# The order of squares and maxima around the gated multiply of a feed-forward stage

## The chip, the core and the metric

The kernel runs on one core of a Trainium2 chip. A core has five engines that run side by side, each through its own instructions in the order written, and that wait for each other by semaphores: TensorE (matmuls, PE in the rows), VectorE (DVE), ScalarE (ACT), GpSimd (POOL) and SyncE (SP, which issues transfers). The metric is the time of one execution on the device in microseconds.

## The reference, cut to what matters

The reference is one decoder layer on x of 16 batches of 128 rows by 512: attention, cross attention, and a feed-forward part with quantised activations and ternary weights. Only the last part matters here:

```python
def activation_quant(x):
    scale = 127.0 / jnp.clip(jnp.max(jnp.abs(x), axis=-1, keepdims=True), 1e-05, None)
    return jnp.clip(jnp.round(x * scale), -128, 127) / scale

def bit_linear(x, w, g):
    xn = rms_norm(x, g)                 # x * rsqrt(mean(x*x) + eps) * g
    ...
    return xq @ wq.T                    # quantised xn, ternary w

y = bit_linear(x, gate_w, gate_norm_w)  # 512 -> 2 * 1408
gate, up = jnp.split(y, 2, axis=-1)
h = gate * jax.nn.sigmoid(gate) * up
return bit_linear(h, down_w, down_norm_w)   # 1408 -> 512
...
x = x + _L0_ffn_ref(_layernorm(x, axis=-1), ...)
```

So each row of h needs two statistics before it can be rounded: the mean of its squares and the largest absolute value of h times the norm weights.

## The kernel before, in words

The attention and the cross attention run first, then `setup_ffn` loads the norm weights, and `ffn` runs the feed-forward part for the 16 batches, one tile of 128 rows each. The hidden width of 1408 is cut into three chunks of 512, 512 and 384 columns (`CHUNKS`), numbered c = 0, 1, 2.

For one batch b the work goes like this. VectorE makes xg (rows less their mean, times g1), its largest value and from it the scale; ScalarE rounds (`rows_rounded`, xr), VectorE clips to bf16 (xq), TensorE turns it (T1) and ScalarE copies it out (xqT). TensorE then computes gate and up of each chunk (`gate_up`, banks Gb and Ub, two of each in turn). For each chunk ScalarE applies silu to the gate (`silu_chunk`, L1512), VectorE multiplies it with the up part into h (`hidden`, L1626), GpSimd multiplies h by g2 into hg (`weighted`, L1565), ScalarE sums the squares of h (`squares`, L1521), and VectorE takes the largest absolute value of hg (`hidden_maximum`, L1635, into hparts). When the three chunks are there, `whole_maximum` and `hidden_scale` on VectorE and a power on GpSimd (f_rms, L1587) give the scale hscale, ScalarE rounds (hr), VectorE clips to bf16 (hq), TensorE turns it (T2), ScalarE copies it out (hqT), TensorE runs the down projection into Yf and VectorE adds the result to X (`added`), which a transfer then writes out.

The batches overlap by steps. Each engine has its own function `step(b)`, called for b = -3 to 17, in which it does pieces for several batches: rows for b + 2 and b + 3, the chunks of b, the rounding of b - 1, the result of b - 2. What order an engine does them in is written out by hand in that function, and is the engine's queue: an instruction that waits holds everything behind it. No planner is involved.

The waits that matter: `hidden(b, c)` waits for its silu; `weighted(b, c)` and `squares(b, c)` wait for h of their chunk; `hidden_maximum(b, c)` waits for hg of its chunk (L1637); `first_squares` (hsum) waits for two squares, `mean_square` (hms) for the third; the power on GpSimd waits for hms, `hidden_scale` for the power and for hmax; `gate_up` of a chunk waits for the h that last read its banks.

Of the kernel before, what the change touches and what calls it, by code (L numbers as in the profile page):

```python
# [9 lines left out]
ALU = mybir.AluOpType  # L10
# [938 lines left out]
def real(b):  # L949

    return not isinstance(b, int) or 0 <= b < B
# [454 lines left out]
def ffn(nc, t, out):  # L1406

    with ExitStack() as ctx:
        def sb(name, shape, dt):
            return ctx.enter_context(nc.sbuf_tensor(f"f_{name}", shape, dt))  # L1410

        def sem(name):
            return ctx.enter_context(nc.semaphore(f"f_{name}"))
# [7 lines left out]
        xg, xr, xq = sb("xg", [P, D], F32), sb("xr", [P, D], F32), sb("xq", [P, D], BF16)  # L1421
# [12 lines left out]
        xg_ready, xr_ready, xq_ready = sem("xg_ready"), sem("xr_ready"), sem("xq_ready")  # L1434
# [10 lines left out]
        def wait(eng, signal, count):  # L1445

            if count > 0:
                eng.wait_ge(signal, count)  # L1448

        def steps(step):  # L1450

            for b in range(-3, B + 2):
                step(b)
# [54 lines left out]
        @block.scalar  # L1508
        def _(act):
            act.preload_act_table(ACT.Silu)  # L1510

            def silu_chunk(b, c):  # L1512
                lo, hi = CHUNKS[c]
                n = NC * b + c
                wait(act, gu_full, n + 1)
                wait(act, f1_ready, b + 1)
                wait(act, h_ready, n - 1)
                act.activation(silu[n % 2][:, 0:hi - lo], Gb[n % 2][:, 0:hi - lo], ACT.Silu,  # L1518
                               scale=f1[:, b % 4:b % 4 + 1]).then_inc(silu_ready, 1)

            def squares(b, c):  # L1521
                lo, hi = CHUNKS[c]
                wait(act, h_ready, NC * b + c + 1)
                wait(act, hms_ready, b)
                wait(act, ss_ready, NC * b + c)
                act.activation(sq[:, 0:hi - lo], h[:, lo:hi], ACT.Square, scale=F ** -0.5 / 127.0,
                               accum_out=ss[:, c:c + 1]).then_inc(ss_ready, 1)

            def rows_rounded(b):
                wait(act, ascale_ready, b + 1)  # L1530
                wait(act, xq_ready, b)
                act.activation(xr[:, :], xg[:, :], ACT.Copy, bias=MAGIC, scale=ascale[:, 0:1]).then_inc(xr_ready, 1)

            def hidden_rounded(b):
                wait(act, hscale_ready, b + 1)
                wait(act, hq_ready, b)
                act.activation(hr[:, :], hg[b % 2][:, :], ACT.Copy, bias=MAGIC, scale=hscale[:, 0:1]).then_inc(hr_ready, 1)  # L1537

            def step(b):
                if real(b - 2):  # L1540
                    wait(act, t2_full, b - 1)
                    act.activation(hqT[:, :], T2[:, 0:F], ACT.Copy).then_inc(hqT_ready, 1)  # L1542
                if real(b - 1):
                    squares(b - 1, 2)
                if real(b):
                    silu_chunk(b, 0)
                    squares(b, 0)
                if real(b - 1):
                    hidden_rounded(b - 1)
                if real(b + 2):  # L1550
                    rows_rounded(b + 2)
                if real(b):
                    silu_chunk(b, 1)
                if real(b + 1):
                    wait(act, t1_full, b + 2)
                    act.activation(xqT[(b + 1) % 2][:, :], T1[:, 0:D], ACT.Copy).then_inc(xqT_ready, 1)
                if real(b):
                    silu_chunk(b, 2)
                    squares(b, 1)

            steps(step)

# [34 lines left out]

        @block.vector
        def _(dve):
            def rows_weighted(b):  # L1600
                wait(dve, xr_ready, b)
                dve.scalar_tensor_tensor(out=xg[:, :], in0=t["X"][:, b, :], scalar=t["mv"][:, b, 0:1], in1=t["g1"][:, :],  # L1602
                                         op0=ALU.subtract, op1=ALU.mult).then_inc(xg_ready, 1)

            def rows_scale(b):
                scale = t["scale"][:, b:b + 1]
                wait(dve, xg_ready, b + 1)
                wait(dve, bound_ready, b)
                dve.tensor_reduce(amax[:, :], xg[:, :], AX.X, ALU.max, apply_absolute_value=True).then_inc(amax_ready, 1)  # L1609
                wait(dve, amax_ready, b + 1)  # L1610
                wait(dve, binv_ready, b)
                wait(dve, f1_ready, b)
                dve.tensor_scalar(bound[:, :], amax[:, :], scale, EPS, ALU.mult, ALU.max).then_inc(bound_ready, 1)
                wait(dve, bound_ready, b + 1)
                wait(dve, ascale_ready, b)
                dve.reciprocal(binv[:, :], bound[:, :]).then_inc(binv_ready, 1)
                wait(dve, binv_ready, b + 1)
                wait(dve, xr_ready, b)
                dve.tensor_scalar(ascale[:, :], binv[:, :], scale, 127.0, ALU.mult, ALU.mult).then_inc(ascale_ready, 1)
# [6 lines left out]
            def hidden(b, c):  # L1626
                lo, hi = CHUNKS[c]
                n = NC * b + c
                wait(dve, silu_ready, n + 1)
                wait(dve, ss_ready, NC * (b - 1) + c + 1)  # L1630
                wait(dve, hg_ready, NC * (b - 1) + c + 1)
                dve.scalar_tensor_tensor(out=h[:, lo:hi], in0=Ub[n % 2][:, 0:hi - lo], scalar=f1[:, b % 4:b % 4 + 1],  # L1632
                                         in1=silu[n % 2][:, 0:hi - lo], op0=ALU.mult, op1=ALU.mult).then_inc(h_ready, 1)

            def hidden_maximum(b, c):  # L1635
                lo, hi = CHUNKS[c]
                wait(dve, hg_ready, NC * b + c + 1)  # L1637
                wait(dve, hmax_ready, b)
                dve.tensor_reduce(hparts[:, c:c + 1], hg[b % 2][:, lo:hi], AX.X, ALU.max, apply_absolute_value=True).then_inc(hparts_ready, 1)  # L1639
# [9 lines left out]
                wait(dve, rms_ready, b)  # L1649
                dve.tensor_tensor(hms[:, :], hsum[:, :], ss[:, 2:3], ALU.add).then_inc(hms_ready, 1)  # L1650

            def whole_maximum(b):
                wait(dve, hparts_ready, NC * (b + 1))
                wait(dve, hbound_ready, b)
                dve.tensor_reduce(hmax[:, :], hparts[:, :], AX.X, ALU.max).then_inc(hmax_ready, 1)

            def hidden_scale(b):
                wait(dve, hmax_ready, b + 1)
                wait(dve, rms_ready, b + 1)
                wait(dve, hinv_ready, b)  # L1660
                wait(dve, f2_ready, b)
                dve.tensor_scalar(hbound[:, :], hmax[:, :], rms[:, 0:1], 127.0 * EPS, ALU.mult, ALU.max).then_inc(hbound_ready, 1)
                wait(dve, hbound_ready, b + 1)
                wait(dve, hscale_ready, b)
                dve.reciprocal(hinv[:, :], hbound[:, :]).then_inc(hinv_ready, 1)
                wait(dve, hinv_ready, b + 1)
                wait(dve, hr_ready, b)
                dve.tensor_scalar(hscale[:, :], hinv[:, :], rms[:, 0:1], 127.0, ALU.mult, ALU.mult).then_inc(hscale_ready, 1)

            def hidden_quantised(b):  # L1670
                wait(dve, hr_ready, b + 1)
                wait(dve, t2_full, b)
                dve.tensor_scalar(hq[:, :], hr[:, :], -MAGIC, 127.0, ALU.add, ALU.min).then_inc(hq_ready, 1)
# [7 lines left out]
            def step(b):  # L1681
                if real(b - 1):
                    hidden_maximum(b - 1, 2)
                    whole_maximum(b - 1)
                    mean_square(b - 1)
                if real(b):
                    hidden(b, 0)
                if real(b - 1):
                    hidden_scale(b - 1)
                if real(b + 2):  # L1690
                    rows_scale(b + 2)
                if real(b - 2):
                    added(b - 2)
                if real(b - 1):
                    hidden_quantised(b - 1)
                if real(b):
                    hidden(b, 1)
                if real(b + 2):
                    rows_quantised(b + 2)
                if real(b):  # L1700
                    hidden_maximum(b, 0)
                    hidden(b, 2)
                    hidden_maximum(b, 1)
                    first_squares(b)
                if real(b + 3):
                    rows_weighted(b + 3)

            steps(step)

# [126 lines left out]
```

## Time and profile before

| | us |
|---|---|
| median of three runs | 1161.35 |
| lowest and highest | 1157.71, 1161.45 |
| the profiled execution | 1161.45 |
| its span in the profile | 1159.6 |
| busy in the span: PE, DVE, ACT, POOL | 1031.3, 788.0, 665.4, 601.7 |

The profile shows one execution. Busy times are sums over the whole span, in which the feed-forward stage is only the last part: its first instruction starts at 997.94 us and its last ends near the span's end. So the shares of the whole say little about it, and the rows below are of that stage alone. "TensorE busy" in them includes matmuls whose ends are modelled, so it overstates how full that engine is. A step of `ffn` can be found by an instruction that comes once in a step and batch, such as the reduction of the third chunk (f_hparts<-f_hg over 128x384).

### The profile page before, as it was taken

How to read it: one execution, taken by the hardware profiler on the slowest of the kernel's cores; microseconds unless marked ns; L12 is line 12 of the kernel's file. 1: busy time of each engine (PE TensorE's matmuls, PEld its weight loads, DVE VectorE, ACT ScalarE, POOL GpSimd, SP SyncE). 2: the span in 40 equal slices, each digit the busy share in tenths (PEclk: the TensorE clock that was granted, in tenths of full speed). 3: DMA queues.
4: the chain of work that ended last, by engine and by line, in shares of the span. 5: the costliest groups of instructions: out<-in, count | busy, mean ns of one | idle time of the engine just before them, and what ended most of it. 6: DMA issues, size and time to landing. Idle time of an engine off the chain costs nothing. (4 is left out here: it accounts for less than half of the span.)

```text
span 1159.6 us, 25175 instructions
## 1 busy us (share of the span) xinstructions
PE 1031.3 (89%) x9604; PEld 774.1 (67%) x9604; DVE 788.0 (68%) x1440; ACT 665.4 (57%) x1204; POOL 601.7 (52%) x584
## 2 busy tenths in 40 slices
PE   6688999999999999999965489999999995389996
PEld 5567878888888888888853256667676762144443
DVE  6577767666666566667743377787877664499995
ACT  5645555445445454555652158676777664288885
POOL 3664657656567565766652523444535333355453
PEclk9899999999999999999986699999999996699999
DMA  9143544333243233232561768787877710000000
GB/s 345 45 164 127 215 155 151 116 143 133 86 148 145 74 145 110 109 146 103 218 218 25 163 159 179 190 185 175 184 186 150 156 40 20 34 19 29 37 29 37
DMA packets 51144, 147.67 MB, mean 127 GB/s; under 512 B 10448, under 2 KB 24272, under 8 KB 39760
## 3 DMA queue, kind: packets, MB, share of 16 engines
q1 hardware_dynamic: 42288, 86.93, 28.2%
q0 software_dynamic: 8064, 58.72, 13.7%
q8 instruction: 79, 1.29, 0.5%
q10 hardware_dynamic: 672, 0.40, 0.1%
q14 instruction: 41, 0.34, 0.1%
HBM read 120.46 MB, written 25.17 MB: 126 GB/s over the span
## 5 line engine op out<-in xcount | busy, mean ns | idle before, releaser
L1292 DVE TENSOR_REDUCE mx<-Sm 128x4 f32<-128x768 f32 x128 | 122.5, 957 | 83.5 <-PE Sm L1033 81.3
L282 PE MATMUL Qb<-a_xTh,WqH 128*128 128x256 f32 x512 | 147.4, 288 | 1.1 <-DVE a_vl L800 0.8
L283 PE MATMUL Qb<-a_xTl,WqH 128*128 128x256 f32 x512 | 146.6, 286 | 0.0
L284 PE MATMUL Qb<-a_xTh,WqL 128*128 128x256 f32 x512 | 146.4, 286 | 0.0
L627 POOL TENSOR_TENSOR a_pr<-a_pr_plain,a_ph 128x512 fp32r<-128x512 f32 x64 | 83.4, 1304 | 110.9 <-ACT a_ph L447 110.8
L740 DVE TENSOR_TENSOR a_turned<-Qb,sinS 64x512 f32<-64x512 f32 (+1 forms) x144 | 94.9, 659 | 65.4 <-PE Qb L284 47.9
L1131 ACT ACTIVATE x_ex<-Se 128x768 f32<-128x768 f32 x128 | 103.8, 811 | 59.7 <-PE Se L1033 59.6
L459 ACT ACTIVATE Lb<-Lb 128x512 f32<-128x512 f32 x64 | 37.2, 582 | 173.6 <-PE Ob L354 173.6
L609 POOL TENSOR_TENSOR a_ql<-a_rot,a_qh 128x512 fp32r<-128x512 f32 x64 | 84.1, 1319 | 100.0 <-ACT a_qh L467 99.9
L367 PE MATMUL Yb<-a_WoH,a_oH 128*128 128x512 f32 x256 | 103.9, 406 | 4.3 <-POOL a_oN L605 4.3
L282 PEld LDWEIGHTS Qb<-a_xTh,WqH 128*128 128x128 f32 x512 | 99.9, 195 | 4.9 <-DVE a_vl L800 1.9
L369 PE MATMUL Yb<-a_WoH,a_oN 128*128 128x512 f32 x256 | 102.0, 398 | 0.0
L368 PE MATMUL Yb<-a_WoL,a_oH 128*128 128x512 f32 x256 | 101.7, 397 | 0.0
L283 PEld LDWEIGHTS Qb<-a_xTl,WqH 128*128 128x128 f32 x512 | 99.8, 195 | 2.4
L284 PEld LDWEIGHTS Qb<-a_xTh,WqL 128*128 128x128 f32 x512 | 99.7, 195 | 0.0
L605 POOL TENSOR_TENSOR a_oN<-a_oN_plain,a_oH 128x512 fp32r<-128x512 f32 x64 | 84.5, 1321 | 4.0 <-ACT a_oH L439 4.0
L1569 POOL TENSOR_TENSOR f_hg<-f_h,g 128x512 f32<-128x512 f32 (+1 forms) x48 | 58.4, 1218 | 50.0 <-DVE f_h L1632 49.1
L756 DVE TRANSPOSE_TENSOR_REDUCE a_rmax<-Sb 128x16 f32<-128x512 f32 x64 | 45.6, 713 | 50.6 <-PE Sb L334 50.5
L1025 PE MATMUL Sm<-band,ident_b 128*64 128x256 bf16 x512 | 53.5, 290 | 22.4 <-DMA K<-k_parts 11.3
L636 POOL TENSOR_TENSOR Dg<-ident,a_negm 32x512 fp32r<-32x512 f32 x64 | 66.5, 1040 | 12.8 <-DVE a_negm L763 10.0
L770 DVE TENSOR_TENSOR a_oN_plain<-Ob,a_rl 128x512 f32<-128x512 f32 x64 | 43.7, 683 | 42.9 <-ACT a_rl L463 42.8
L1025 PEld LDWEIGHTS Sm<-band,ident_b 128*64 128x64 bf16 x512 | 18.4, 109 | 81.1 <-issue 42.5
(200 smaller groups left out, 2791.0 us busy)
## 6 DMA issues: line engine op xcount, KB each, us to landing
a_WoH<-wo_parts POOLq DMA_DIRECT2D x28, 1024.0 KB, 5.1
a_WoL<-wo_parts POOLq DMA_DIRECT2D x28, 1024.0 KB, 7.1
K<-k_parts SPq DMA_DIRECT2D x32, 256.0 KB, 7.6
q_parts<-x_qp SPq DMA_DIRECT2D x16, 384.0 KB, 2.9
k_parts<-x_kp SPq DMA_DIRECT2D x16, 384.0 KB, 3.4
Q<-q_parts SPq DMA_DIRECT2D x16, 384.0 KB, 5.3
a_w_stage<-in_gateT SPq DMA_DIRECT2D x8, 704.0 KB, 4.2
x_w_stage<-in_gateT SPq DMA_DIRECT2D x8, 704.0 KB, 5.2
```

What stands on the lines that cost most here:

```text
L282: pe.matmul(out, w_hi(k), xTh[:, k, :], start=(k == 0), stop=False)
L283: pe.matmul(out, w_hi(k), xTl[:, k, :], start=False, stop=False)
L284: mm = pe.matmul(out, w_lo(k), xTh[:, k, :], start=False, stop=(k == KD - 1))
L367: pe.matmul(Yb[s % 2][:, :], high, WoH[u % 2][:, i, :], start=(i == 0), stop=False)
L368: pe.matmul(Yb[s % 2][:, :], high, WoL[u % 2][:, i, :], start=False, stop=False)
L369: mm = pe.matmul(Yb[s % 2][:, :], low, WoH[u % 2][:, i, :], start=False, stop=(i == HG - 1))
L605: pool.tensor_tensor(oL[:, s % 2, :], oN[:, s % 2, :], oH[:, s % 2, :].bitcast(F32), ALU.subtract).then_inc(oL_ready, 1)
L609: pool.tensor_tensor(rot_dst(False, True, par, r), rbuf(par, r)[:, 0:rot_width(r)], rot_dst(True, False, par, r).bitcast(F32), ALU.subtrac ...
L627: pool.tensor_tensor(pl[:, :], pr[:, :], ph[:, :].bitcast(F32), ALU.subtract).then_inc(pl_ready, 1)
L740: dve.tensor_tensor(dst[to:to + hi - lo, 0:width].rearrange("p (j c) -> p j c", c=P), bank[lo:hi, 0:width].rearrange("p (j c) -> p j c", c=P),
L1131: act.activation(ex[:, (PAIRS * b + p) % RING, 4 * hf * WIN:4 * (hf + 1) * WIN].rearrange("p (j c) -> p j c", j=2), Se[:, :, 0:2 * WIN], A ...
L1292: dve.tensor_reduce(mx[:, half, at:at + 4].rearrange("p (j a) -> p j a", j=2), Sm[:, :, 0:2 * WIN].rearrange("p j (a c) -> p j a c", a=2), ...
```

## The change

Only `step` functions of ScalarE and VectorE in `ffn` change, and two helpers of VectorE are merged into others. The same instructions are issued, in another order.

On ScalarE `squares(b, 0)` goes behind `hidden_rounded(b - 1)`, and `squares(b, 1)` ahead of `silu_chunk(b, 2)`. On VectorE `hidden_maximum(b, 0)` goes ahead of `hidden(b, 1)`, `hidden_maximum(b, 1)` ahead of `hidden(b, 2)`, and the reduction over the three parts (hmax) moves from before `hidden(b, 0)` into `hidden_scale`, behind it. `rows_weighted` is written out where it was called.

```diff
@@ scalar
                 if real(b):
                     silu_chunk(b, 0)
-                    squares(b, 0)
                 if real(b - 1):
                     hidden_rounded(b - 1)
+                if real(b):
+                    squares(b, 0)
                 if real(b + 2):
                     rows_rounded(b + 2)
...
                 if real(b):
+                    squares(b, 1)
                     silu_chunk(b, 2)
-                    squares(b, 1)
@@ vector
-            def whole_maximum(b):
+            def hidden_scale(b):
                 wait(dve, hparts_ready, NC * (b + 1))
                 wait(dve, hbound_ready, b)
                 dve.tensor_reduce(hmax[:, :], hparts[:, :], AX.X, ALU.max).then_inc(hmax_ready, 1)
-
-            def hidden_scale(b):
                 wait(dve, hmax_ready, b + 1)
                 wait(dve, rms_ready, b + 1)
...
                 if real(b - 1):
                     hidden_maximum(b - 1, 2)
-                    whole_maximum(b - 1)
                     mean_square(b - 1)
...
                 if real(b):
+                    hidden_maximum(b, 0)
                     hidden(b, 1)
                 if real(b + 2):
                     rows_quantised(b + 2)
                 if real(b):
-                    hidden_maximum(b, 0)
+                    hidden_maximum(b, 1)
                     hidden(b, 2)
-                    hidden_maximum(b, 1)
                     first_squares(b)
```

VectorE in the second half of a steady step, before: f_hq is the clipping of batch b - 1, f_h the multiply of chunk 1 and then 2, f_xq the clipping of rows, f_hparts the maxima, f_xg the rows of b + 3.

```order
L1673 TENSOR_SCALAR f_hq<-f_hr 128x1408
L1632 SCALAR_TENSOR_TENSOR f_h<-Ub1,f_f1,f_silu1 128x512
L1624 TENSOR_SCALAR f_xq<-f_xr 128x512
L1639 TENSOR_REDUCE f_hparts<-f_hg0 128x1
L1632 SCALAR_TENSOR_TENSOR f_h<-Ub0,f_f1,f_silu0 128x384
L1639 TENSOR_REDUCE f_hparts<-f_hg0 128x1
L1644 TENSOR_SCALAR f_hsum<-f_ss 128x1
L1602 SCALAR_TENSOR_TENSOR f_xg<-X,mv,g1 128x512
L1639 TENSOR_REDUCE f_hparts<-f_hg0 128x1
L1655 TENSOR_REDUCE f_hmax<-f_hparts 128x1
L1650 TENSOR_TENSOR f_hms<-f_hsum,f_ss 128x1
L1632 SCALAR_TENSOR_TENSOR f_h<-Ub1,f_f1,f_silu1 128x512
```

The same place after the change:

```order
L1667 TENSOR_SCALAR f_hq<-f_hr 128x1408
L1635 TENSOR_REDUCE f_hparts<-f_hg0 128x1
L1628 SCALAR_TENSOR_TENSOR f_h<-Ub1,f_f1,f_silu1 128x512
L1620 TENSOR_SCALAR f_xq<-f_xr 128x512
L1635 TENSOR_REDUCE f_hparts<-f_hg0 128x1
L1628 SCALAR_TENSOR_TENSOR f_h<-Ub0,f_f1,f_silu0 128x384
L1640 TENSOR_SCALAR f_hsum<-f_ss 128x1
L1700 SCALAR_TENSOR_TENSOR f_xg<-X,mv,g1 128x512
L1635 TENSOR_REDUCE f_hparts<-f_hg0 128x1
L1646 TENSOR_TENSOR f_hms<-f_hsum,f_ss 128x1
L1628 SCALAR_TENSOR_TENSOR f_h<-Ub1,f_f1,f_silu1 128x512
L1651 TENSOR_REDUCE f_hmax<-f_hparts 128x1
```

The first maximum now stands between f_hq and the f_h of chunk 1, and the second between f_xq and the f_h of chunk 2, so that only f_xq stands between the f_h of chunk 1 and the maximum of that chunk.

ScalarE in a steady step, before: f_silu 512 wide is chunk 0, then chunk 1, and 384 wide chunk 2; f_sq are the squares, f_hr and f_xr the roundings, f_hqT and f_xqT the copies.

```order
L1526 ACTIVATE f_sq,f_ss<-f_h 128x384
L1518 ACTIVATE f_silu1<-Gb1,f_f1 128x512
L1526 ACTIVATE f_sq,f_ss<-f_h 128x512
L1537 ACTIVATE f_hr<-f_hg0,f_hscale 128x1408
L1532 ACTIVATE f_xr<-f_xg,f_ascale 128x512
L1518 ACTIVATE f_silu0<-Gb0,f_f1 128x512
L1556 ACTIVATE f_xqT0<-T1 128x512
L1518 ACTIVATE f_silu1<-Gb1,f_f1 128x384
L1526 ACTIVATE f_sq,f_ss<-f_h 128x512
L1542 ACTIVATE f_hqT<-T2 128x1408
```

And after:

```order
L1526 ACTIVATE f_sq,f_ss<-f_h 128x384
L1518 ACTIVATE f_silu1<-Gb1,f_f1 128x512
L1537 ACTIVATE f_hr<-f_hg0,f_hscale 128x1408
L1526 ACTIVATE f_sq,f_ss<-f_h 128x512
L1532 ACTIVATE f_xr<-f_xg,f_ascale 128x512
L1518 ACTIVATE f_silu0<-Gb0,f_f1 128x512
L1557 ACTIVATE f_xqT0<-T1 128x512
L1526 ACTIVATE f_sq,f_ss<-f_h 128x512
L1518 ACTIVATE f_silu1<-Gb1,f_f1 128x384
L1542 ACTIVATE f_hqT<-T2 128x1408
```

The square of chunk 0 now stands behind f_hr, and the square of chunk 1 between f_xqT and the silu of chunk 2.

## Rows read from the trace of the kernel before

**Rows 1.** Windows: ten steps; span, busy PE, PEld, DVE, ACT, POOL, clock, DMA.

```profile
1035.06:1122.04 86.98, 84.92 (x504) 41.41 (x503) 84.42 (x202) 71.97 (x130) 45.52 (x60) 1.00 0.08 31
```

**Rows 2.** Waits, same steps: waiter, what ended it, total us, times, longest.

```profile
POOL f_hg L1569 <- DVE f_h L1632: 26.4, 21, 2.4
ACT f_sq L1526 <- DVE f_h L1632: 16.1, 11, 1.5
```

**Rows 3.** Timeline, one steady step: start, duration, engine, line, operation, out<-in.

```profile
1060.33 0.54 DVE L1639 TENSOR_REDUCE f_hparts<-f_hg 128x1 f32<-128x384 f32 x1
...
1061.14 0.75 DVE L1632 SCALAR_TENSOR_TENSOR f_h<-Ub,f_f,f_silu 128x512 f32<-128x512 f32 x1
...
1061.89 0.21 DVE L1662 TENSOR_SCALAR f_hbound<-f_hmax,f_rms 128x1 f32<-128x1 f32 x1
...
1061.93 0.63 ACT L1526 ACTIVATE f_sq<-f_h 128x512 f32<-128x512 f32 x1 [1.50 <-DVE f_h L1632]
...
1062.33 0.21 DVE L1668 TENSOR_SCALAR f_hscale<-f_hinv,f_rms 128x1 f32<-128x1 f32 x1
...
1062.58 1.47 ACT L1537 ACTIVATE f_hr<-f_hg,f_hscale 128x1408 f32<-128x1408 f32 x1
...
1063.95 0.71 ACT L1532 ACTIVATE f_xr<-f_xg,f_ascale 128x512 f32<-128x512 f32 x1
...
1064.41 0.88 DVE L1673 TENSOR_SCALAR f_hq<-f_hr 128x1408 bf16<-128x1408 f32 x1
...
1064.57 0.67 ACT L1518 ACTIVATE f_silu<-Gb,f_f 128x512 f32<-128x512 f32 x1
...
1065.27 0.75 DVE L1632 SCALAR_TENSOR_TENSOR f_h<-Ub,f_f,f_silu 128x512 f32<-128x512 f32 x1
...
1065.93 0.42 DVE L1624 TENSOR_SCALAR f_xq<-f_xr 128x512 bf16<-128x512 f32 x1
...
1066.10 2.45 POOL L1569 TENSOR_TENSOR f_hg<-f_h,g 128x512 f32<-128x512 f32 x2 [2.44 <-DVE f_h L1632]
...
1066.27 0.68 DVE L1639 TENSOR_REDUCE f_hparts<-f_hg 128x1 f32<-128x512 f32 x1
...
1066.86 0.61 DVE L1632 SCALAR_TENSOR_TENSOR f_h<-Ub,f_f,f_silu 128x384 f32<-128x384 f32 x1
...
1067.52 0.69 DVE L1639 TENSOR_REDUCE f_hparts<-f_hg 128x1 f32<-128x512 f32 x1
...
1068.24 0.86 DVE L1602 SCALAR_TENSOR_TENSOR f_xg<-X,mv,g 128x512 f32<-128x512 f32 x1
...
1069.03 0.54 DVE L1639 TENSOR_REDUCE f_hparts<-f_hg 128x1 f32<-128x384 f32 x1
```

**Rows 4.** Chain of waits: start, duration; the f_hg of chunks 1, 2, 1.

```profile
1066.10 1.39 POOL f_hg L1569
...
1067.55 1.00 POOL f_hg L1569
...
1143.16 1.10 POOL f_hg L1569
```

**Rows 5.** Timeline: the maximum of chunk 2 of batches 0, 2, 12 and 15.

```profile
1016.21 0.54 DVE L1639 TENSOR_REDUCE f_hparts<-f_hg 128x1 f32<-128x384 f32 x1
...
1034.24 0.54 DVE L1639 TENSOR_REDUCE f_hparts<-f_hg 128x1 f32<-128x384 f32 x1
...
1121.22 0.54 DVE L1639 TENSOR_REDUCE f_hparts<-f_hg 128x1 f32<-128x384 f32 x1
...
1145.41 0.55 DVE L1639 TENSOR_REDUCE f_hparts<-f_hg 128x1 f32<-128x384 f32 x1
```

**Rows 6.** Windows at the stage's start and end, columns as in rows 1.

```profile
1022.20:1025.80 3.60, 3.60 (x10) 1.31 (x9) 3.47 (x9) 2.62 (x6) 2.18 (x2) 0.53 0.00 0
...
1140.00:1146.00 6.00, 4.10 (x30) 2.28 (x28) 4.75 (x8) 4.83 (x8) 2.83 (x4) 1.00 0.12 44
...
1152.30:1155.50 3.20, 3.14 (x8) 1.19 (x9) 0.00 (x0) 0.00 (x1) 0.00 (x0) 0.50 0.00 0
```

More of the change, by code:

```diff
@@ L1599, in _ @@
         def _(dve):
[L1600 to L1603, printed above, removed]
             def rows_scale(b):
@@ L1700, in step @@
                 if real(b):
-                    hidden_maximum(b, 0)
+                    hidden_maximum(b, 1)
                     hidden(b, 2)
-                    hidden_maximum(b, 1)
                     first_squares(b)
                 if real(b + 3):
-                    rows_weighted(b + 3)
+                    wait(dve, xr_ready, b + 3)
+                    dve.scalar_tensor_tensor(out=xg[:, :], in0=t["X"][:, b + 3, :], scalar=t["mv"][:, b + 3, 0:1], in1=t["g1"][:, :],
+                                             op0=ALU.subtract, op1=ALU.mult).then_inc(xg_ready, 1)
             steps(step)
```

## The prediction, made before the changed kernel was run

> **What bounds the kernel now.** The change touches only the last stage, the feed-forward network, so I read the trace there. Names are b for the batch of a step, h0, h1, h2 for its three `hidden` multiplies on VectorE, m0, m1, m2 for its three `hidden_maximum` reductions, hg0, hg1, hg2 for GpSimd's three multiplications by g2, and sq0 to sq2 for ScalarE's squares.
>
> First the windows over ten steps in the steady part, the 86.98 us from one m2 (1034.24 + 0.82, so that it starts at h0) to the same place ten steps on: PE 84.92 and VectorE 84.42 busy, ScalarE 71.97, GpSimd 45.52, the clock of TensorE at full (2.4 GHz, granted 1.00) [rows 1]. A step is 8.70 us. Two engines look full, and which of them sets the step has to be read elsewhere. The waits say who is idle: GpSimd sat 26.4 us before its hg, ScalarE 16.1 us before a square, both held by VectorE's h; no row names VectorE as waiting [rows 2]. That is the picture of an engine that never waits and for which the others wait. The one step printed in order of time confirms it: each VectorE row starts within 0.1 us of the end of the one before [rows 3]. So VectorE in its written order is the bound, and any wait put into it is paid in full, sixteen times, unless it lies where VectorE already waits.
>
> The chain of waits names GpSimd's hg as its largest line, but the same rows show why: hg1 takes 1.39 us from 1066.10, to 1067.49 [rows 4], and m1 starts at 1067.52 [rows 3]. Today m1 is reached just in time: hg1's latency is covered by three VectorE instructions that stand between h1 and m1, which are xq, m0 and h2. That is the cover which the change touches.
>
> **The change, part by part.** No instruction is added or removed on any engine, so no work term exists; all is order.
>
> *m0 goes ahead of h1, m1 ahead of h2.* Before, the step splits at three places [rows 3]: from m2 (1060.33) to h1 (1065.27) 4.94 us, from h1 to m1 (1067.52) 2.25 us, from m1 to the next m2 (1069.03) 1.51 us; sum 8.70. After:
> - m2 to h1. m0 now stands in this part. Its hg0 can start at h0's end (1061.14 + 0.75) and takes 1.39 at most, so it is there by 1063.4 and m0 only takes its slot, 1066.27 to 1066.86 = 0.59. The part becomes 4.94 + 0.59 = 5.53. ScalarE must have silu1 by then; see the next edit: 5.6 at the latest.
> - h1 to m1. m1 still waits for hg1. hg1 starts 0.08 after h1's end (1065.27 + 0.75 = 1066.02, 1066.10), lasts 1.39 and releases m1 0.03 later: 2.25 us, exactly as now. Only xq now covers it: VectorE is free again 0.66 + 0.34 = 1.00 us after h1's start, and waits 1.25 us. Before, m0 and h2 filled that time.
> - m1 to m2. Now h2 stands in it, and hg2 behind h2. m1 to h2 takes the 0.59 of a reduction's slot; h2 ends 0.61 later; 0.08 to hg2's start, 1.00 for hg2 [rows 4], 0.03 to the release: 2.31 us. VectorE would have been there after 0.59 + (0.72 − 0.08, h2 being 0.08 shorter than a reduction, and the small sum behind it) + 0.79 (xg's slot) = 2.02, so there is a second wait, of 0.29. Before, hg2 ran right behind hg1 and was ready early.
>
> New step: 5.53 + 2.25 + 2.31 = 10.1 us, 1.40 more than 8.70. The two waits, 1.25 and 0.29, less the small wait for hg1 that m1 has today (0.14: h2 to m1 is 0.66 where the row's duration of 0.61 asks 0.52), give the same 1.40.
>
> *What bounds hg1's price.* The term hangs on hg1's duration while VectorE is idle, which no row shows. From both sides: it cannot be under 1.10, which a 512-wide hg1 took at 1143.16 beside reductions and an h [rows 4], nor have I a reason for more than the 1.39. I take 1.39, since xq, the instruction beside hg1 at 1065.93 in the steady step and absent at 1143.16, runs beside its start in the new order too. The low end gives 0.29 less on each of 15 steps, 4.4 us.
> The Trainium skill (GPSIMD Engine Reference, "Key points") says that GpSimd shares its SBUF interfaces with VectorE and contends with two-port and two-input instructions there. By that rule hg1 would be shorter beside an idle VectorE and the sum nearer to the low end; the 1.10 and 1.39 of rows 4 agree with it in direction.
>
> *sq0 goes behind hr on ScalarE.* hr starts at 1062.58, when hscale (1062.33 + 0.21 = 1062.54) is ready; sq0 (1061.93, 0.63) fills a time in which hr could not run [rows 3]. So moving it gains nothing at hr and adds its 0.65 behind it: hr at 2.25 after m2, sq0 at 3.62 (hr's slot, 1062.58 to 1063.95), xr at 4.27, silu1 at 4.89 (slot 0.62), h1 possible 0.70 later, at 5.59. VectorE is there at 5.53. Cost 0 to 0.06 a step; it is covered only because m0 has moved too. Alone it would cost 0.65.
>
> *sq1 ahead of silu2.* silu2 now waits for h1's end and one square: about 0.06 + 0.61 + 0.58 = 1.3 us after h1's end, while h2 can start only 0.59 behind m1, 2.1 us after h1's end. Covered: 0. Without the wait at m1 it would hold h2 itself.
>
> *hmax behind h0.* One instruction of about 0.2 us changes places with h0, and hbound waits for rms on GpSimd either way. I take 0, with 0.1 us a step as bound on both sides. The inlined functions issue the same instructions: 0.
>
> **TensorE.** Its next gate/up matmuls start when h1 frees the bank. From h1 to the next silu1 it has 8 matmuls, 11 down matmuls and 8 more, all 512 wide. At half clock 8 of them took 3.14 us [rows 6], so 27 take 10.6 there and, as an estimate, 5.3 at the full clock. The new step leaves it 10.1 − 0.75 − 0.70 = 8.6, out of which some 0.8 may go into waiting for ScalarE's hqT. It becomes idle more, and is not the bound at the full clock.
>
> **Sum over the stage.** The marks are m2 of the batches [rows 5].
> - Batch 0, m2 at 1016.21: here m0 lies in idle time already, so only the last part counts, 2.31 − 1.51 = +0.8.
> - Two steps to 1034.24, now 18.03 (some of it TensorE at half clock, [rows 6]): 20.2, +2.2.
> - Ten steps to 1121.22: 10 × 1.40 = +14.0.
> - Three steps to 1145.41, now 24.19. Rows lack the work for further batches, so VectorE has slack before and hg1 is shorter (1.10 at the last). New: 10.1; then hq is held by hr (2.25 + 1.47 + 0.04 = 3.76), plus 0.86 and 0.59 to h1 = 5.2, plus about 2.1 and 2.3 = 9.6; and 9.5. Sum 29.2, +5.0.
> - After that nothing moves.
>
> Together +22.0. The profiled execution took 1161.45 us (span 1159.6 and 1.85 around it), and the median of the runs shown is 1161.35. So 1161.45 + 22.0 = 1183.5 us.
>
> **The rivals.**
>
> *A. Only the first wait counts.* If hg1 is at 1.10 throughout and the wait for hg2 closes as well, the step grows by 1.40 − 0.29 − 0.29 = 0.8 and the total by about 13 to 17: 1174 to 1178. For it: the spread of hg in rows 4. Against it: hg2 was 1.00 with any neighbour, and it cannot start before h2 ends.
>
> *B. TensorE's clock falls.* The new step leaves TensorE idle for 2 us in 10, in gaps under 1 us. The trace shows falls to half clock (1.2 GHz, granted 0.53 and 0.50) at 1022.20 and at 1152.30, both behind a stretch with gaps of over 1.4 us and little more than transposes, and none in 1140 to 1146, where 4.10 of 6.00 us were busy [rows 6]. At half clock throughout, the path from h1 to the next silu1 is 10.6, plus 0.1 to start, plus 0.70 and 0.75: 12.2 us a step, +3.5 on 8.70, some +56 in all: 1217. It decides only from the point where the slack of 8.6 − 5.3 − 0.8 = 2.5 us is used up, that is about 5 us of half clock a step; a fall as long as the 3.60 us row costs 1.8 and stays hidden.
> The Trainium skill (TensorE: Matmul & The Clock Gate, "A second HAM failure mode: psum-queue depth-cycling") describes a kernel whose short idle times between groups of matmuls make the clock swing. By that rule rival B would come about in every step; the row of 1140 to 1146 does not agree with it, the one of 1022.20 leaves room.
>
> *C. Not slower.* The mechanism: hr is held by sq0 and not by hscale, ScalarE's chain hr, xr, silu1, h1 is the cycle, and with sq0 out of the way it closes up to 0.65 us earlier each step, up to −10 us: 1151; or, where m1's wait falls just into that gain, no change. For it: the 16.1 us that ScalarE waits in front of sq0, with hr queued behind [rows 2]. Against it: hr starts 0.04 us behind hscale's end, and VectorE, which has no idle time, gets the same work. It would decide only if hg1 were ready within 0.34 us (xq's slot) of m1's turn; the shortest hg of any width is 1.00.
>
> **How the numbers follow.** The forecast has 0.84, A 0.07, B 0.06, C 0.03. Below lie the 4.4 us of the short hg1 and 0.1 us a step for hmax, above the same 0.1 and 0.06 of silu1; a run more or less moves by 0.3% (3.5 us), which is also what a measurement can tell from no change. Range: 1177.5 to 1189; A's slower half and B's small falls are in it. Slower: the forecast, A and B, 0.97. C splits into 0.01 faster and 0.02 the same.
>
> **What would show it.** Right: in the waits of the steady part a new row, VectorE f_hparts held by GpSimd f_hg, about 1.5 us a step in two waits, the longest 1.2 to 1.3, with VectorE's busy share falling to 8.4 in 10.1; ten steps taking 101 us; ScalarE's wait for h before sq0 gone, and hr still 0.04 behind hscale; granted clock 1.00; silu1 ready just as VectorE comes to h1. Wrong: a step under 9.6 (hg1's price was less, or VectorE did other work there), over 10.6 (the clock or silu1 bounds), or a first wait at h1 or h2 in place of m1, which would say that the moved squares cost what I set at nothing.

## The result: slower by 2.4%, and the profile after

The changed kernel took 1188.05 us in the median of four runs (1186.67 to 1192.29), against 1161.15 for the kernel before. The ratio is 1.0242, with an interval of 1.0223 to 1.0261, so about 28 us on 1161. The forecast was +22.0 us. On the median of 1161.35 shown ahead of it the ratio gives 1189.5, just beyond the upper end of the range, 1189.0; the median itself, 1188.05, lies inside it, near that end. The direction and the two waits were as forecast. The price of the second wait was not: it was taken from a GpSimd instruction that got another neighbour by the change. The profiled execution took 1187.43 us, with a span of 1185.6, 26.0 more than before.

The windows over ten steps, from the m2 of batch 2 to that of batch 12, answer [rows 1]:

```profile
1037.74:1142.83 105.09, 84.71 (x502) 41.09 (x500) 82.36 (x201) 73.78 (x130) 50.94 (x60) 1.00 0.07 26
```

Ten steps take 105.09 us instead of 86.98, a step 10.51 instead of 8.70. TensorE and VectorE do the same work as before and are now idle for some 2 us in each step; the granted clock stays at 1.00. GpSimd is the one engine that is busy for longer, 50.94 instead of 45.52 us with the same 60 instructions: 0.54 us a step have been added to instructions that nobody changed. This is the first sign of what the forecast missed.

The waits of the same steps, which answer [rows 2]:

```profile
POOL f_hg L1570 <- DVE f_h L1628: 43.8, 20, 3.1
ACT f_hr L1537 <- DVE f_hscale L1662: 25.2, 10, 2.5
DVE f_hparts L1635 <- POOL f_hg L1570: 21.5, 21, 1.2
...
ACT f_sq L1526 <- DVE f_h L1628: 6.1, 20, 0.3
```

The third row is the one that was forecast, VectorE held by GpSimd's hg, twice in each step. ScalarE's wait in front of sq0 has gone (6.1 us are left, in front of sq1 and sq2), and its idle time, 2.5 us in each step, stands now in front of hr, which waits for hscale: moving sq0 won nothing.

One steady step in order of time (start, duration, engine, line, operation; the bracket holds the idle time before it and who ended it), which answers [rows 3]:

```profile
1069.25 0.55 DVE L1635 TENSOR_REDUCE f_hparts<-f_hg 128x1 f32<-128x384 f32 x1 [0.89 <-POOL f_hg L1570]
...
1071.08 0.21 DVE L1662 TENSOR_SCALAR f_hscale<-f_hinv,f_rms 128x1 f32<-128x1 f32 x1
...
1071.32 1.47 ACT L1537 ACTIVATE f_hr<-f_hg,f_hscale 128x1408 f32<-128x1408 f32 x1 [2.52 <-DVE f_hscale L1662]
...
1073.93 0.67 ACT L1518 ACTIVATE f_silu<-Gb,f_f 128x512 f32<-128x512 f32 x1
...
1074.63 0.75 DVE L1628 SCALAR_TENSOR_TENSOR f_h<-Ub,f_f,f_silu 128x512 f32<-128x512 f32 x1
...
1075.30 0.41 DVE L1620 TENSOR_SCALAR f_xq<-f_xr 128x512 bf16<-128x512 f32 x1
...
1075.46 1.38 POOL L1570 TENSOR_TENSOR f_hg<-f_h,g 128x512 f32<-128x512 f32 x1 [3.06 <-DVE f_h L1628]
...
1076.87 0.69 DVE L1635 TENSOR_REDUCE f_hparts<-f_hg 128x1 f32<-128x512 f32 x1 [1.16 <-POOL f_hg L1570]
...
1077.48 0.61 DVE L1628 SCALAR_TENSOR_TENSOR f_h<-Ub,f_f,f_silu 128x384 f32<-128x384 f32 x1
...
1078.12 0.74 DVE L1700 SCALAR_TENSOR_TENSOR f_xg<-X,mv,g 128x512 f32<-128x512 f32 x1
...
1078.16 1.56 POOL L1570 TENSOR_TENSOR f_hg<-f_h,g 128x384 f32<-128x384 f32 x1 [1.32 <-DVE f_h L1628]
...
1079.76 0.55 DVE L1635 TENSOR_REDUCE f_hparts<-f_hg 128x1 f32<-128x384 f32 x1 [0.90 <-POOL f_hg L1570]
```

From m2 (1069.25) to h1 (1074.63) it is 5.38 us, from h1 to m1 (1076.87) 2.24, from m1 to the next m2 (1079.76) 2.89; before, 4.94, 2.25 and 1.51. m1 waits 1.16 us for hg1, m2 0.90 for hg2. The row to look at is hg2: 1.56 us for 384 columns, where it took 1.00 before [rows 4]. Its neighbour is xg, which starts 0.04 us ahead of it.

The last three steps have no xg, since there are no further rows to prepare. There the same hg2 takes 1.00 us again, with everything else beside it (h2, sq2) as it was:

```profile
1151.05 0.61 DVE L1628 SCALAR_TENSOR_TENSOR f_h<-Ub,f_f,f_silu 128x384 f32<-128x384 f32 x1
...
1151.74 1.00 POOL L1570 TENSOR_TENSOR f_hg<-f_h,g 128x384 f32<-128x384 f32 x1 [1.32 <-DVE f_h L1628]
...
1152.77 0.55 DVE L1635 TENSOR_REDUCE f_hparts<-f_hg 128x1 f32<-128x384 f32 x1 [0.99 <-POOL f_hg L1570]
```

The stage, cut at the marks of [rows 5], the first gate matmul (1004.70 before, 1003.91 after) and the end of the span:

| stretch | before | after | change | forecast |
|---|---|---|---|---|
| first gate matmul to m2 of batch 0 | 11.51 | 12.79 | +1.3 | +0.8 |
| two steps, to batch 2 | 18.03 | 21.03 | +3.0 | +2.2 |
| ten steps, to batch 12 | 86.98 | 105.10 | +18.1 | +14.0 |
| three steps, to batch 15 | 24.19 | 28.81 | +4.6 | +5.0 |
| to the end | 14.19 | 13.96 | −0.2 | 0 |
| sum | 154.90 | 181.69 | +26.8 | +22.0 |

The rest, −0.8 us, lies ahead of the stage, in the start of its first matmul, where the kernels are the same.

### The profile page after: what moved, and what is told of

The parts are those of the page before. It is cut to its first block and busy times, and to the rows that moved or that the text cites. A ratio compares the mean times of both kernels' runs of the same rounds, so it can differ in the third digit from the quotient of the medians.

```text
span 1185.6 us, 25175 instructions
## 1 busy us (share of the span) xinstructions
PE 1027.3 (87%) x9604; PEld 768.0 (65%) x9604; DVE 785.5 (66%) x1440; ACT 668.3 (56%) x1204; POOL 609.1 (51%) x584
## 5 line engine op out<-in xcount | busy, mean ns | idle before, releaser
L1570 POOL TENSOR_TENSOR f_hg<-f_h,g 128x512 f32<-128x512 f32 (+1 forms) x48 | 65.6, 1366 | 77.3 <-DVE f_h L1628 75.5
L1214 POOL TENSOR_TENSOR x_gate<-x_gate,x_ctxb 128x512 f32<-128x512 f32 x16 | 20.3, 1267 | 101.5 <-ACT x_gate L1159 101.5
```

The source lines that it names most:

```text
L1570: pool.tensor_tensor(hg[b % 2][:, lo:hi], h[:, lo:hi], t["g2"][:, lo:hi], ALU.mult).then_inc(hg_ready, 1)
```

## The experiments

Totals move by some us from execution to execution for reasons outside this stage (its first matmul starts between 1003 and 1008 us in the profiled executions). So each experiment is read by three numbers: the time of all, as a ratio to the kernel before; the stage, from the first gate matmul to the end of the span in its profile; and the step, over the ten steps from batch 2 to batch 12. The intervals of the changed kernel, e3, e4 and e9 overlap in part, and so do those of e1 and e7, and of e1 and e10: what sets these apart is the step and the durations in it, not the total.

| kernel | ratio, interval | stage us | step us |
|---|---|---|---|
| before | 1 | 154.9 | 8.70 |
| changed | 1.0242 (1.0223 to 1.0261) | 181.7 | 10.51 |
| e1_hmax_only | 0.9976 (0.9962 to 0.9991) | 152.9 | 8.51 |
| e2_scalar_only | 1.0147 (1.0123 to 1.0171) | 170.0 | 9.73 |
| e3_maxima_only | 1.0255 (1.0232 to 1.0278) | 184.0 | 10.61 |
| e4_rows_in_wait | 1.0205 (1.0178 to 1.0231) | 181.3 | 10.38 |
| e5_second_back | 1.0122 (1.0102 to 1.0142) | 167.3 | 9.54 |
| e7_two_gaps | 0.9993 (0.9980 to 1.0007) | 152.9 | 8.51 |
| e9_xg_second | 1.0220 (1.0205 to 1.0236) | 180.6 | 10.37 |
| e10_spread | 0.9963 (0.9949 to 0.9977) | 150.3 | 8.42 |

### The move of hmax alone

```diff
                 if real(b - 1):
                     hidden_maximum(b - 1, 2)
-                    whole_maximum(b - 1)
                     mean_square(b - 1)
                 if real(b):
                     hidden(b, 0)
                 if real(b - 1):
+                    whole_maximum(b - 1)
                     hidden_scale(b - 1)
```

> The kernel before with one edit: the reduction over the three parts (hmax) stands behind h0 instead of ahead of it. In the trace of the changed kernel the time from m2 to h1, less m0's slot of 0.59, was 4.79 us where the kernel before has 4.94. My theory: hmax reads what m2 has just written, so ahead of h0 it is paid with the whole of m2's latency (m2 to hms 0.68 us before, 0.47 after); behind h0 that is hidden. VectorE has no slack, so the step falls by 0.10 to 0.18 us to about 8.55, and the total by 1.6 to 2.9 us, to some 1159 (ratio 0.998). Rival, the prediction's own value: no change, a step of 8.70, since hbound waits for rms on GpSimd either way.

Measured: 1159.56 us, ratio 0.9976, the step 8.51. The timeline of a step of this kernel shows why:

```profile
1067.89 0.54 DVE L1639 TENSOR_REDUCE f_hparts<-f_hg 128x1 f32<-128x384 f32 x1
...
1068.35 0.14 DVE L1650 TENSOR_TENSOR f_hms<-f_hsum,f_ss 128x1 f32<-128x1 f32 x1
...
1069.08 0.14 DVE L1655 TENSOR_REDUCE f_hmax<-f_hparts 128x1 f32<-128x3 f32 x1
...
1069.26 0.21 DVE L1662 TENSOR_SCALAR f_hbound<-f_hmax,f_rms 128x1 f32<-128x1 f32 x1
```

The kernel before, in the same place:

```profile
1060.90 0.16 DVE L1655 TENSOR_REDUCE f_hmax<-f_hparts 128x1 f32<-128x3 f32 x1
1061.01 0.16 DVE L1650 TENSOR_TENSOR f_hms<-f_hsum,f_ss 128x1 f32<-128x1 f32 x1
...
1061.25 0.54 POOL L1587 TENSOR_TENSOR f_rms<-f_hms,half 128x1 f32<-128x1 f32 x1 [1.39 <-DVE f_hms L1650]
```

hms, which does not need m2's result, starts 0.46 us behind m2's start, where it stood at 0.68 before (1060.33 to 1061.01), and hbound follows m2 by 1.37 us instead of 1.56 [rows 3]. Of the 0.22 us by which hms is earlier, one half is m2's result: hmax, which reads it, started 0.57 behind m2, where hms starts after 0.46. The other half, 0.11, is hmax's own slot. Behind h0 that slot costs little. Before, hbound started 0.10 behind the end of rms (1061.79 and 1061.89), the same distance as at 1146.99, where the profile names rms as what hbound waits for; with hmax in front of it hbound comes 0.91 behind hms instead of 0.88. So the gain is 0.22 less 0.03, 0.19 us a step. The forecast had set this edit at nothing, and it is the only part of the change that gains.

### ScalarE's moves alone

```diff
                     silu_chunk(b, 0)
-                    squares(b, 0)
                 if real(b - 1):
                     hidden_rounded(b - 1)
+                if real(b):
+                    squares(b, 0)
...
+                    squares(b, 1)
                     silu_chunk(b, 2)
-                    squares(b, 1)
```

> The kernel before with ScalarE's two moves alone (sq0 behind hr, sq1 ahead of silu2); VectorE as before. Theory: both are free in the changed kernel only because VectorE's waits and m0 cover them. Alone, silu1 comes 0.6 us later and holds h1 (a wait on silu before h1 of about 0.6), and silu2 comes 0.78 + 0.61 + 0.56 = 2.0 us behind h1's start, where h2 stood at 1.59, so h2 waits 0.4, m1 then 0.28 later than now. Step 8.70 + 0.6 + 0.28 = 9.6, total about +14 us, 1175. Rival: ScalarE had 1.5 us of idle time a step, so its order is free: 1161.

Measured: 1177.7 us, ratio 1.0147, the step 9.73 where 9.6 was expected. The timeline:

```profile
1061.97 0.75 DVE L1633 SCALAR_TENSOR_TENSOR f_h<-Ub,f_f,f_silu 128x512 f32<-128x512 f32 x1 [0.58 <-ACT f_silu L1518]
...
1063.98 0.62 DVE L1633 SCALAR_TENSOR_TENSOR f_h<-Ub,f_f,f_silu 128x384 f32<-128x384 f32 x1 [0.33 <-ACT f_silu L1518]
...
1064.68 1.00 POOL L1570 TENSOR_TENSOR f_hg<-f_h,g 128x384 f32<-128x384 f32 x1 [0.49 <-DVE f_h L1633]
...
1065.23 1.00 DVE L1603 SCALAR_TENSOR_TENSOR f_xg<-X,mv,g 128x512 f32<-128x512 f32 x1
```

h1 waits 0.58 us for silu1 and h2 0.33 for silu2. ScalarE's idle time was no reserve: it lay in front of an instruction (hr) that waited for VectorE, and what is moved behind hr comes at a place where ScalarE has none. The row of xg shows one thing more: here hg2 (1064.68) starts ahead of xg (1065.23) and keeps its 1.00 us, and xg takes 1.00 instead of 0.74 (0.86 in the kernel before). Those 0.14 us on top are about what the step has beyond the 9.6.

### The maxima alone

```diff
                 if real(b):
+                    hidden_maximum(b, 0)
                     hidden(b, 1)
                 if real(b + 2):
                     rows_quantised(b + 2)
                 if real(b):
-                    hidden_maximum(b, 0)
+                    hidden_maximum(b, 1)
                     hidden(b, 2)
-                    hidden_maximum(b, 1)
                     first_squares(b)
```

> The kernel before with VectorE's two maxima moved alone (m0 ahead of h1, m1 ahead of h2); ScalarE and hmax as before. Theory: these two moves are the whole loss. m2 to h1 4.94 + 0.59, h1 to m1 2.24, m1 to m2 2.89 with hg2 at 1.56 us: a step of 10.66, total about +29 us, 1190, slightly above the changed kernel because hmax's gain is missing. Rival: ScalarE's moves carry part of the loss, then this kernel is clearly faster than the changed one (under 1183).

Measured: 1191.12 us, ratio 1.0255, the step 10.61. The two maxima on VectorE bear the whole loss, and a little more than it, since hmax's gain is missing:

```profile
1060.42 0.55 DVE L1639 TENSOR_REDUCE f_hparts<-f_hg 128x1 f32<-128x384 f32 x1 [0.89 <-POOL f_hg L1569]
...
1065.90 0.74 DVE L1632 SCALAR_TENSOR_TENSOR f_h<-Ub,f_f,f_silu 128x512 f32<-128x512 f32 x1
...
1068.14 0.69 DVE L1639 TENSOR_REDUCE f_hparts<-f_hg 128x1 f32<-128x512 f32 x1 [1.16 <-POOL f_hg L1569]
...
1069.43 1.56 POOL L1569 TENSOR_TENSOR f_hg<-f_h,g 128x384 f32<-128x384 f32 x1 [1.32 <-DVE f_h L1632]
...
1071.02 0.55 DVE L1639 TENSOR_REDUCE f_hparts<-f_hg 128x1 f32<-128x384 f32 x1 [0.89 <-POOL f_hg L1569]
```

m2 to h1 is 5.48, h1 to m1 2.24, m1 to m2 2.88. So the costs of the parts do not add up: ScalarE's moves cost 1.03 us a step alone and hardly anything beside the maxima, because silu1 and silu2 are late at places where VectorE is late already. (m0 to h1 is 0.59 here and 0.68 in the changed kernel, so 0.09 of it is left.)

### xg in the wait for hg1

```diff
                 if real(b + 2):
                     rows_quantised(b + 2)
+                if real(b + 3):
+                    (xg of b + 3)
                 if real(b):
                     hidden_maximum(b, 1)
                     hidden(b, 2)
                     first_squares(b)
-                if real(b + 3):
-                    (xg of b + 3)
```

> The changed kernel with xg moved ahead of m1, into the 1.2 us in which VectorE waits for hg1; away from hg2. Theory (GpSimd's multiply and VectorE's xg, which reads two tensors in SBUF, hold each other off): hg2 falls from 1.56 to 1.00 us, hg1 rises from 1.39 to about 2.1 because xg now runs beside it, so the step hardly gains: 5.38 + 2.96 + 2.31 = 10.65, total 1190. Rival (hg2's 1.56 has another cause, its neighbour sq2 on ScalarE or its start right behind h2): hg1 stays at 1.39 and xg is hidden; with hg2 at 1.56 the step stays near 10.5, with hg2 at 1.00 it is 9.93 and the total 1178.

Measured: 1185.94 us, ratio 1.0205, the step 10.38. Neither expectation came true in full. The timeline:

```profile
1064.29 1.39 POOL L1570 TENSOR_TENSOR f_hg<-f_h,g 128x512 f32<-128x512 f32 x1 [3.05 <-DVE f_h L1628]
...
1064.46 1.76 DVE L1696 SCALAR_TENSOR_TENSOR f_xg<-X,mv,g 128x512 f32<-128x512 f32 x1
...
1066.15 0.67 DVE L1635 TENSOR_REDUCE f_hparts<-f_hg 128x1 f32<-128x512 f32 x1
...
1067.43 1.01 POOL L1570 TENSOR_TENSOR f_hg<-f_h,g 128x384 f32<-128x384 f32 x1 [1.75 <-DVE f_h L1628]
```

hg2 is at 1.01, as the theory had it, but hg1 stays at 1.39, as the rival had it, and xg takes 1.76 us instead of 0.74. xg ends at 1066.22, which is 0.54 behind hg1's end (1065.68). So the two do hold each other off, but not in the direction that I had assumed: here hg1 had started 0.17 us ahead of xg, and it was xg that stood still. The wait of 1.16 us was not filled: VectorE spent it inside xg. The theory was changed to this: of the two, the one that starts first runs at full pace.

### m1 put back behind h2

```diff
                 if real(b):
-                    hidden_maximum(b, 1)
                     hidden(b, 2)
+                    hidden_maximum(b, 1)
                     first_squares(b)
```

> The changed kernel with m1 alone put back behind h2; m0, hmax and ScalarE's moves stay. Theory: hg1's wait is then mostly covered by xq and h2, but h2 waits for silu2 (2.0 us behind h1's start, as measured where ScalarE's moves stood alone), m1 follows at 2.53 instead of 2.24, and hg2 starts before xg, so it takes 1.00 us and xg is stretched to 1.0. Step 5.38 + 2.53 + 1.63 = 9.54, 0.97 less than the changed kernel, total about 1174. Rival: the waits for hg are not the cause, and the kernel stays above 1184.

Measured: 1173.56 us, ratio 1.0122, the step 9.54, as expected to the hundredth.

```profile
1061.05 0.62 DVE L1628 SCALAR_TENSOR_TENSOR f_h<-Ub,f_f,f_silu 128x384 f32<-128x384 f32 x1 [0.93 <-ACT f_silu L1518]
...
1061.58 0.67 DVE L1635 TENSOR_REDUCE f_hparts<-f_hg 128x1 f32<-128x512 f32 x1
...
1061.74 1.00 POOL L1570 TENSOR_TENSOR f_hg<-f_h,g 128x384 f32<-128x384 f32 x1 [0.49 <-DVE f_h L1628]
...
1062.29 0.99 DVE L1700 SCALAR_TENSOR_TENSOR f_xg<-X,mv,g 128x512 f32<-128x512 f32 x1
```

The waits for hg are gone, and the first wait is now that of h2 for silu2 (0.93 us), so sq1 ahead of silu2 costs as soon as nothing covers it. hg2, started 0.55 us ahead of xg, takes 1.00.

### The small sum ahead of m1

```diff
                     hidden(b, 2)
-                    hidden_maximum(b, 1)
                     first_squares(b)
+                    hidden_maximum(b, 1)
```

This stands on the kernel with hmax behind h0.

> The kernel before with hmax behind h0 (which gave a step of 8.50) and also the small sum hsum ahead of m1, into the 0.14 us that VectorE waits there for hg1. Theory: between h1 and the next m2 VectorE is tied to GpSimd at both ends: m1 starts when hg1 is ready, and xg, which starts behind hg2, ends 0.55 behind hg2's end. So moving hsum gains nothing: step 8.50, ratio to the one with hmax alone 1.000 (0.9976 of before). Rival: VectorE's own work is the bound, and 0.12 us a step less waiting gives 8.38 and a ratio to before of 0.996.

Measured: 1159.85 us, ratio 0.9993, the step 8.51 and the stage 152.9, both the same as with hmax alone. The ratio's interval overlaps that of hmax alone; its profiled execution came to the stage 2.8 us later, with the same code ahead of it.

```profile
1069.17 0.69 DVE L1639 TENSOR_REDUCE f_hparts<-f_hg 128x1 f32<-128x512 f32 x1
...
1069.77 0.98 DVE L1602 SCALAR_TENSOR_TENSOR f_xg<-X,mv,g 128x512 f32<-128x512 f32 x1
...
1070.67 0.54 DVE L1639 TENSOR_REDUCE f_hparts<-f_hg 128x1 f32<-128x384 f32 x1
```

m1 starts where it did, and xg, though it starts 0.1 us earlier relative to m1 (0.60 behind it instead of 0.73), is stretched from 0.85 to 0.98 us and m2 follows m1 by the same 1.50. Filling the wait of 0.14 us moved it into xg. So even in the kernel before VectorE is tied to GpSimd from h1 to m2, although the waits name no such wait [rows 2].

### xg a moment later

```diff
                     first_squares(b)
+                    pause(b)      # the small sum once more, into a spare tile
                 if real(b + 3):
                     (xg of b + 3)
```

This stands on the changed kernel.

> The changed kernel with one more instruction of 0.2 us (the small sum once more, into a spare tile) in front of xg. In the changed kernel xg starts 0.04 us ahead of hg2, and hg2 takes 1.56. Theory: whichever of GpSimd's multiply and VectorE's two-input xg starts first runs at full pace and the other stands still until it has finished. With xg about 0.1 later hg2 is first: hg2 1.00, xg stretched from 0.74 to about 1.4 (its end 0.55 behind hg2's), m1 to m2 2.75 instead of 2.89, the step 10.37 although an instruction is added; total 1186. Rival (both share the memory at a common rate, whoever is first): hg2 stays near 1.5, xg near 0.75, the step grows by 0.0 to 0.1.

Measured: 1186.56 us, ratio 1.0220, the step 10.37 and the stage 180.6, 1.1 less than the changed kernel, with an instruction more. By the totals alone the two cannot be told apart.

```profile
1069.68 0.20 DVE L1650 TENSOR_SCALAR f_spare<-f_ss 128x1 f32<-128x1 f32 x1
...
1069.73 1.01 POOL L1571 TENSOR_TENSOR f_hg<-f_h,g 128x384 f32<-128x384 f32 x1 [1.32 <-DVE f_h L1629]
...
1069.81 1.48 DVE L1705 SCALAR_TENSOR_TENSOR f_xg<-X,mv,g 128x512 f32<-128x512 f32 x1
```

hg2 is now 0.08 us ahead of xg instead of 0.04 behind it, and takes 1.01 us instead of 1.56; xg takes 1.48 instead of 0.74 and ends 0.55 behind hg2's end. A shift of 0.13 us changes which of the two is stretched. Sharing at a common rate, the rival, would have stretched both either way.

### A version from what was found

```diff
+                if real(b + 3):
+                    rows_weighted(b + 3)       # xg, where GpSimd is idle
                 if real(b):
                     hidden(b, 1)
-                if real(b + 2):
-                    rows_quantised(b + 2)      # xq, now on ScalarE ahead of sq0
-                if real(b):
                     hidden_maximum(b, 0)
                     hidden(b, 2)
-                    hidden_maximum(b, 1)
                     first_squares(b)
+                    hidden_maximum(b, 1)
                 if real(b + 3):
-                    rows_weighted(b + 3)
+                    rows_maximum(b + 3)        # the largest value, out of rows_scale
```

The move of hmax behind h0 and ScalarE's part of the edit are left out of the lines above.

> A version from what was found: the kernel before with hmax behind h0, xg moved ahead of h1 (GpSimd is idle there), its largest value taken between m1 and m2 (a reduction, which does not hold GpSimd off), hsum ahead of m1, and the clipping of the rows, xq, done by ScalarE in its idle time ahead of sq0, without the minimum with 127, which leaves that one operation out. Theory by slots: m2 to h1 4.95, h1 to m1 2.14 (hg1 at 1.28 without xq beside it), m1 to m2 1.26, a step of 8.35, 0.15 less than with hmax alone; total about 1156.5. Rival: TensorE, with some 8.0 us of work and waits for hq and hqT in a step, becomes the bound at 8.5 or more, and nothing is won on hmax alone (1159).

Measured: 1155.88 us, ratio 0.9963 (0.9949 to 0.9977), the stage 150.3, faster than both kernels. It is not quite the same work: xq on ScalarE leaves out the minimum with 127, and an instruction of 0.42 us has left VectorE for ScalarE.

```profile
1061.39 0.75 DVE L1642 SCALAR_TENSOR_TENSOR f_h<-Ub,f_f,f_silu 128x512 f32<-128x512 f32 x1
...
1062.22 2.23 POOL L1577 TENSOR_TENSOR f_hg<-f_h,g 128x512 f32<-128x512 f32 x2 [2.95 <-DVE f_h L1642]
...
1063.52 0.69 DVE L1649 TENSOR_REDUCE f_hparts<-f_hg 128x1 f32<-128x512 f32 x1 [0.15 <-POOL f_hg L1577]
...
1064.13 0.68 DVE L1616 TENSOR_REDUCE f_amax<-f_xg 128x1 f32<-128x512 f32 x1
...
1064.72 0.54 DVE L1649 TENSOR_REDUCE f_hparts<-f_hg 128x1 f32<-128x384 f32 x1
...
1068.29 0.89 DVE L1683 TENSOR_SCALAR f_hq<-f_hr 128x1408 bf16<-128x1408 f32 x1 [0.31 <-ACT f_hr L1542]
...
1069.09 0.75 DVE L1610 SCALAR_TENSOR_TENSOR f_xg<-X,mv,g 128x512 f32<-128x512 f32 x1
...
1069.76 0.74 DVE L1642 SCALAR_TENSOR_TENSOR f_h<-Ub,f_f,f_silu 128x512 f32<-128x512 f32 x1
```

A step is 8.37 us (h1 at 1061.39 and at 1069.76); the 8.42 of the table includes one of 8.85 at the start. xg and hg no longer meet: xg is back at 0.75, hg1 and hg2 take 2.23 together, and between m1 and m2 stands a reduction, which delays neither. The waits left are 0.15 for hg1 and 0.31 for hr.

## Why the prediction was right about the waits and wrong about the price of one

**What bounds the kernel: right.** VectorE in its written order set the step, and two waits put into it were paid in full. The experiment with the maxima alone has the whole loss, and putting m1 back took 0.97 us a step off. One part of the reading was too simple: in the kernel before VectorE was not quite "an engine that never waits". It was held by GpSimd there too, 0.14 us in front of m1, which the prediction saw, and 0.12 us inside xg, which it took for work.

**m2 to h1, forecast 5.53, measured 5.38: the step on hmax failed.** The prediction took 0 for hmax behind h0, with 0.1 on both sides. It gains 0.19 us a step: hms, and h0 behind it, no longer stand behind m2's result and hmax, and hbound had been waiting for rms anyway, as the prediction says. Against it stands 0.09 at h1, which the other parts of the change brought: silu1 ends at 1074.60 (1073.93 + 0.67) and h1 starts at 1074.63, 0.68 behind m0 instead of 0.59. The prediction had 0 to 0.06 for this. The rest of the difference, some 0.05, is hq's slot, 0.80 us in front of m0 (1073.15 to 1073.95), where the 0.86 in front of h1 [rows 3] was kept.

**h1 to m1, forecast 2.25, measured 2.24: right.** The bound below it was not. The 1.10 us read for the hg1 at 1143.16 in the chain of waits [rows 4] is the part of it that lies on the chain. The timeline of the kernel before has the instruction itself:

```profile
1143.16 1.27 POOL L1569 TENSOR_TENSOR f_hg<-f_h,g 128x512 f32<-128x512 f32 x1 [2.55 <-DVE f_h L1632]
```

Without xq beside it hg1 takes 1.27 to 1.28, in both kernels, and 1.38 or 1.39 with xq started ahead of it. The low end of the range rested on a row of the wrong view.

**m1 to m2, forecast 2.31, measured 2.89: this is the term that was mis-sized.** The prediction put hg2 at 1.00 us because it had taken 1.00 in the kernel before, and called that true "with any neighbour". In the order before, hg2 ran directly behind hg1 and started at 1067.55, 0.69 us ahead of xg; being first, it was never delayed, and xg was: 0.86 us in the profile of before [rows 3], where it takes 0.74 when nothing is beside it. That 0.12 was the trace's own sign. In the new order hg2 waits for h2, starts 0.04 behind xg, and takes 1.56. The 0.56 us, on the thirteen batches that have an xg, are 7.3 us. The 0.15 us by which m2 to h1 was shorter give back 2.3 on fifteen steps. Together with the forecast's 22.0 that makes 27.0, where the stage lost 26.8.

The rule of the Trainium skill that the prediction weighed (GPSIMD Engine Reference, "Key points": contention for the SBUF interfaces with VectorE's two-port instructions and those with two SBUF inputs) names this very case, since xg has two inputs in SBUF. The prediction applied it to hg1 alone, where it would have shortened an instruction, and not to hg2, which the change brings next to xg. The trace agrees with the rule, 1.56 us against 1.00; and the runs show further, for these two instructions, that the one that starts first is not slowed.

**ScalarE's moves: right but for the 0.09 at h1.** hr still follows hscale by 0.03 (1071.32 behind 1071.08 + 0.21). The prediction said that sq0's move alone would cost 0.65 and that sq1's move was covered only by m1's wait; the experiments show 0.58 at h1, and 0.33 or 0.93 us of waiting at h2 as soon as m1's wait is gone.

**The last three steps, forecast +5.0, measured +4.6.** These have no xg, so hg2 is 1.00 and the forecast was near.

**The rivals.** A (the second wait closes) went the other way. C (not slower) fell as argued: idle time only moved from in front of sq0 to in front of hr. B (the clock falls) did not come about in the steady part, with 1.00 granted over ten steps. The rule that the prediction weighed there (the Trainium skill, TensorE: Matmul & The Clock Gate, "A second HAM failure mode: psum-queue depth-cycling") would have the clock swing; the trace does not agree, with gaps of 0.5 to 0.9 us between TensorE's groups in each step. It came only at the end: under the last down matmuls, as in the kernel before [rows 6], and one time more, behind the longest gap, 2.92 us, in front of the down matmuls of batch 14:

```profile
1170.40:1174.70 4.30, 4.23 (x11) 1.37 (x11) 1.57 (x8) 1.65 (x3) 1.74 (x3) 0.60 0.00 0
```

Their eleven matmuls took 4.23 us instead of 2.55, and `added` held the last hq for 0.2 us. The stretch behind the m2 of batch 15 is no longer for it than before (13.96 us against 14.19).

**Left open.** The mechanism behind the exclusion is inferred from who is stretched. Which instructions exclude each other is known for a few only. A reduction, with one input in SBUF, does not hold hg2 off: in the kernel before m1 started 0.03 us ahead of hg2, and they took 0.69 us [rows 3] and 1.00 us [rows 4], no more than elsewhere. But xq, with one input as well, does lengthen hg1, by 0.11 us, when it starts 0.16 or 0.17 ahead. So the number of inputs alone does not tell, and no run shows what in xq makes the difference.

## What to carry to other kernels

A wait costs what the instructions behind it can no longer cover: before moving a consumer nearer to its producer, add up what stood between them. An instruction keeps its duration only as long as its neighbours stay: when an order changes, list for each GpSimd instruction which VectorE instruction will now run beside it, those with two SBUF inputs above all, and which of the two will start first, since in these runs it is the later one that is stretched. And take durations from the timeline of the instruction, since a row of the chain may hold only the part that lies on the chain.

## What the hardware showed that was not expected

- GpSimd's multiply of 128x384 and VectorE's 128x512 instruction with two SBUF inputs exclude each other in effect. hg2 takes 1.56 us when it starts 0.04 behind xg, 1.00 or 1.01 when it starts ahead of it; xg takes 0.74 alone, 0.86, 1.00, 1.48 and 1.76 when it starts 0.69, 0.55, 0.08 and (behind the wider hg1) 0.17 us behind GpSimd. In each of these the stretched xg ends 0.54 to 0.55 us behind the end of the multiply.
- Because of this VectorE can be tied to GpSimd without a wait in any view: busy time in xg of 0.98 instead of 0.74 us is a wait in disguise.
- An instruction that reads the result of the reduction just before it starts later than one that does not: hmax 0.57 us behind m2's start, hms in its place 0.46. Together with hmax's slot of 0.11 us this pushed hms, and h0 behind it, back by 0.22.
